# Three engines instead of two make the column one-hots of an edge-counting stage

**Profiler page.** One profiled execution on the slowest core, in us unless ns is written; L12 is line 12 of the kernel. 1 busy time (PEld: TensorE's weight loads), 2 busy tenths in 40 slices (PEclk: granted clock), 3 DMA queues, 4 the chain that ended last, 5 costly groups with the idle time before them and its releaser, 6 DMA issues. The chain is left out here.

```text
span 3926.8 us, 50824 instructions
## 1 busy us (share of the span) xinstructions
PE 2471.6 (63%) x14770; PEld 1793.8 (46%) x14771; DVE 2248.3 (57%) x6530; ACT 708.0 (18%) x1066; POOL 1752.0 (45%) x1836
## 2 busy tenths in 40 slices
PE   0786999999999926565645666653333335555543
PEld 0554666666666524444434454432323325555443
DVE  5996555555555636777756777762232334554545
ACT  0881000000000022323222333310000012222201
POOL 0220000000000047777747777727777767777720
PEclk9998999999999957777767777776666666676667
DMA  2000000000000054444434555522122124444410
GB/s 64 1 2 1 0 0 0 0 0 0 0 0 0 1 151 132 142 143 136 127 108 131 152 159 152 143 84 58 58 58 58 58 80 136 130 131 135 120 34 18
DMA packets 140010, 284.77 MB, mean 73 GB/s; under 512 B 35800, under 2 KB 78404, under 8 KB 139780
## 3 DMA queue, kind: packets, MB, share of 16 engines
q0 software_dynamic: 77760, 204.68, 18.4%
q1 hardware_dynamic: 22540, 52.95, 4.1%
q10 hardware_dynamic: 39552, 25.22, 2.1%
HBM read 255.28 MB, written 26.53 MB: 72 GB/s over the span
## 5 line engine op out<-in xcount | busy, mean ns | idle before, releaser
L947 PE MATMUL hop_ps<-parts,counts 128*128 128x384 bf16 (+1 forms) x6250 | 1019.4, 326 | 24.3 <-DVE parts L974 24.3
L1707 POOL DMA_INDIRECT t_rows<-gat_table,t_src x880 | 834.0, 948 | 346.5 <-issue 196.5
L947 PEld LDWEIGHTS hop_ps<-parts,counts 128*128 (+1 forms) x6250 | 613.1, 98 | 430.3 <-issue 31.6
L1786 PE MATMUL t_sum_ps<-t_rows,t_onehot 128*128 128x264 f32 x1760 | 513.1, 462 | 230.4 <-DVE t_rows L1847 230.4
L1786 PEld LDWEIGHTS t_sum_ps<-t_rows,t_onehot 128*128 128x128 f32 x1760 | 406.7, 235 | 325.3 <-issue 218.5
L1982 POOL DMA_INDIRECT t_rows<-rel_table_b,t_rel x440 | 417.8, 949 | 202.8 <-issue 103.6
L2106 POOL DMA_INDIRECT t_rows<-kv_table_b,t_src x440 | 415.9, 945 | 152.1 <-issue 104.5
L1354 POOL MEMSET t_stage<- 1x321 f16 x1 | 0.4, 359 | 1053.6 <-POOLq L106 1053.6
L2000 PE MATMUL t_sum_ps<-t_rows,t_onehot 128*128 128x128 f32 x880 | 158.9, 365 | 325.8 <-DMA t_rows<-rel_table_b,t_rel 325.8
L2000 PEld LDWEIGHTS t_sum_ps<-t_rows,t_onehot 128*128 128x128 f32 x880 | 155.1, 278 | 333.7 <-issue 333.7
L1847 DVE TENSOR_TENSOR t_rows<-t_rows,t_small_ps 128x256 f32<-128x256 f32 x880 | 295.5, 420 | 0.6 <-ACT t_small_ps L1735 0.6
(11 more groups left out here) (370 smaller groups left out, 2998.0 us busy)
## 6 DMA issues: line engine op xcount, KB each, us to landing
t_dst_wide<-dst_row SPq DMA_DIRECT2D x72, 576.0 KB, 4.2
t_rows<-gat_table,t_src POOLq DMA_INDIRECT x880
rel_table_b<-t_stage ACTq DMA_DIRECT2D x25, 512.0 KB, 3.8
t_rows<-rel_table_b,t_rel POOLq DMA_INDIRECT x440, 2.5
t_rows<-kv_table_b,t_src POOLq DMA_INDIRECT x440
gat_table<-t_own ACTq DMA_DIRECT2D x10, 520.0 KB, 4.2
kv_table_b<-t_fresh ACTq DMA_DIRECT2D x5, 512.0 KB, 3.0
out<-x SPq DMA_DIRECT2D x1, 1536.0 KB
```

The source lines that it names most:

```text
L947: last = nc.tensor.matmul(ps[bank][0:m, 0:PARTS * D], counts[:, k, columns], parts[old][:, k, :], start=(k == 0), stop=(k == NB - 1))
L1707: c.nc.gpsimd.indirect_dma_start(t.rows[:, slot(k), 0:FW], None, self.table, bass.IndirectOffsetOnAxis(ap=t.src[:, k:k + 1], axis=0)).then ...
L1786: c.nc.tensor.matmul(t.pa[b % 2][:, 0:RW], t.onehot[:, hot_at(k), :], t.rows[:, slot(k), :], start=(n == 0), stop=(n == len(ks) - 1)).then ...
```

**Old kernel.**

| what | value |
|---|---|
| time, median of 3 runs | 3929.28 us (3928.38 to 3933.97) |
| profiled execution: its time, its span | 3928.64 us, 3926.8 us |
| busy over the span: TensorE, VectorE, ScalarE, GpSimd | 63%, 57%, 18%, 45% |
| first and last start of a matmul of the counting | 108.3 us, 315.1 us |
| tile one-hots by VectorE (L863), median | 436 ns |
| source one-hot by VectorE (L857) | 815 ns |
| one split of the digits by VectorE (L869, L870) | 483 ns each |
| the integer copy by ScalarE (L773) | 673 ns |
| two source one-hots of neighbouring blocks, starts | 199.51 us, 207.93 us |

**Reference program.**

```python
edge_index = jnp.stack([src, dst])
deg = jnp.maximum(segment_sum(ones(dst.shape), dst, 3125), 1.0)
deg_isqrt = deg ** (-0.5)
def _L0(h, norm, src, dst):          # APPNP, h0 = h
    for _ in range(10):
        msgs = (h * norm)[src]
        agg = segment_sum(msgs, dst, 3125)
        h = agg * norm * 0.9 + h0 * 0.1
    return h
x = _layernorm(x + _L0(x, deg_isqrt[:, None], src, dst))
...
# then a GAT, a relational and a transformer layer, each with a norm
```

**Patch.** In each block GpSimd makes tiles 1, 7 and 10, ScalarE tiles 4 and 13, and VectorE the other 13. GpSimd uses the instruction that VectorE uses. Its order in a block is: tile 1, the two unpackings of the block before, tile 7, tile 10. TensorE waits on a semaphore of GpSimd for its tiles. The split of the digits stays in VectorE's order where it was, at tile 7 of the next block.

```diff
--- before.py
+++ after.py
@@ -684,7 +684,8 @@
 JH = JW // 2
 HALF = CAP // 2
 RING = 6
-BY_ACT = (3, 9, 15)
+BY_ACT = (4, 13)
+BY_POOL = (1, 7, 10)
 assert FIELDS * VARIANTS == NB and RUN * 2 ** (BITS * (FIELDS - 1)) < 2 ** 24
 
 
@@ -719,13 +720,15 @@
         total = c.sb(ctx, "cnt_total", [P, 2])
         ps = [ctx.enter_context(nc.psum_tensor(f"cnt_ps{i}", [P, 1024], f32)) for i in range(2)]
         pd, pt = c.banks(ctx, "deg_ps", 2)
-        step, made, known, src_hot, dve_hot, act_hot, apart_known, used, as_int, digits, unpacked, degrees, totalled, checked = (
-            c.sem(f"cnt_{n}") for n in ("step", "made", "known", "src_hot", "dve_hot", "act_hot", "apart_known", "used", "as_int",
+        step, made, known, src_hot, dve_hot, pool_hot, act_hot, apart_known, used, as_int, digits, unpacked, degrees, totalled, checked = (
+            c.sem(f"cnt_{n}") for n in ("step", "made", "known", "src_hot", "dve_hot", "pool_hot", "act_hot", "apart_known", "used", "as_int",
                                         "digits", "unpacked", "degrees", "totalled", "checked"))
         act_tiles = [k for b in range(NB) for n, k in enumerate(tiles_of(b)) if n in BY_ACT]
-        dve_tiles = [k for k in range(TILES) if k not in act_tiles]
+        pool_tiles = [k for b in range(NB) for n, k in enumerate(tiles_of(b)) if n in BY_POOL]
+        dve_tiles = [k for k in range(TILES) if k not in act_tiles and k not in pool_tiles]
         act_at = {k: n + 1 for n, k in enumerate(act_tiles)}
         dve_at = {k: n + 1 for n, k in enumerate(dve_tiles)}
+        pool_at = {k: n + 1 for n, k in enumerate(pool_tiles)}
         groups = [list(tiles_of(b))[h:h + HALF] for b in range(NB) for h in range(0, len(tiles_of(b)), HALF)]
         group_of = {k: (g, n) for g, ks in enumerate(groups) for n, k in enumerate(ks)}
 
@@ -747,10 +750,26 @@
                 nc.gpsimd.iota(iota_c[:, :], [[1, JW]], base=0, channel_multiplier=0,
                                allow_small_or_imprecise_dtypes=True).then_inc(made, 1)
                 nc.gpsimd.memset(one[:, :], 1.0).then_inc(made, 1)
-                for b in range(NB):
+                pool.wait_ge(known, 2)
+                pool.wait_ge(made, 3)
+
+                def column_hot(k):
+                    if k >= RING:
+                        pool.wait_ge(used, k - RING + 1)
+                    nc.gpsimd.tensor_scalar(hot[:, k % RING, :], iota_c[:, :], column[:, k:k + 1], unit[:, k:k + 1], ALU.is_equal, ALU.mult).then_inc(pool_hot, 1)
+
+                def unpack(b):
                     pool.wait_ge(digits, 2 * b + 2)
                     nc.gpsimd.tensor_copy(target(b, 3), digit(b, 3)).then_inc(unpacked, 1)
                     nc.gpsimd.tensor_copy(target(b, 4), digit(b, 4)).then_inc(unpacked, 1)
+                for b in range(NB):
+                    mine = [k for k in tiles_of(b) if k in pool_at]
+                    column_hot(mine[0])
+                    if b:
+                        unpack(b - 1)
+                    for k in mine[1:]:
+                        column_hot(k)
+                unpack(NB - 1)
 
             @block.scalar
             def _(act):
@@ -806,6 +825,8 @@
                         pe.wait_ge(src_hot, g + 1)
                         if k in act_at:
                             pe.wait_ge(act_hot, act_at[k])
+                        elif k in pool_at:
+                            pe.wait_ge(pool_hot, pool_at[k])
                         else:
                             pe.wait_ge(dve_hot, dve_at[k])
                         for h in range(2):
```

**Effect.** Run time went up by 3.2%.

The changed kernel takes 4,054.76 us (median of 8 runs) against 3,930.16 us for the kernel before; the ratio is 1.0317, with a 95% interval of 1.0306 to 1.0328. That is 124.6 us more, where I had forecast about 34.

A forecast was written before the change was run, and what follows sets the result against it. In the counting stage, a serial loop through GpSimd's tile 7 was to bound each block instead of VectorE's list: from 8.4 to some 9.8 us, +34 us over 24 blocks on 3,929, giving 3,963 us (range 3,936 to 3,990).

The forecast's parts named there:

- the side: Whole kernel: slower by over 0.2%, chance 0.80; faster by over 0.2% had 0.12, within 0.2% had 0.08.
- the price of that instruction: Counting stage, GpSimd's one-hot: priced by the cast of the same 640 elements, 0.8 to 1.3 us for tile 7.
- The prediction's loop: Counting stage, from tile 7 used through ScalarE, the splits and GpSimd's casts to TensorE's next tile 7: 9.6 to 10.1 us.
- GpSimd's two casts: Unpacking in the counting stage: 0.81 us, or 1.57 us beside a busy VectorE; 2.4 us for both in the loop.
- VectorE did turn idle: Counting stage: the ring of six lets VectorE run only to tile 12 meanwhile, so it idles; a block takes some 9.8 us.
- the order on GpSimd: Counting stage: tile 7 follows the unpacking, which needs split digits; said to decide. If digits came early: 7.7 us a block.
- VectorE's slowing beside GpSimd: Counting stage: seven VectorE one-hots took 3.38 us instead of 2.58 beside GpSimd's cast, eating most of the 0.7 us.
- the 0.7 us: Counting stage: saving per block from removing two of VectorE's 15 column one-hots, 0.37 us each.

**Why the prediction was wrong.**

The forecast had the side right and the size wrong: it said 3,963 us (3,936 to 3,990), 34 us more than before, and the kernel took 4,054.76 us, 124.6 us more.

**The main cause is the time that GpSimd takes for one one-hot, in a loop that every block has to pass.** It takes 2.51 us with VectorE idle, 2.61 us in the changed kernel. With the two casts of the unpacking, 2.15 us, three of them are 10.0 us of GpSimd's work in each block, more than the 8.46 us that a block took before. Two of the three, tiles 7 and 10, stand in the longest chain of a block, which took 13.7 us: the casts 2.1 us, the two one-hots 5.2 us, and 6.3 us from TensorE's taking tile 10 over its tiles up to 17, ScalarE's tile 4 and integer copy, and VectorE's split to the next cast. With GpSimd making half of each of its tiles, a one-hot of 1.6 us, and VectorE the other half, the kernel took 4,009.31 us: 44 of the 125 us were gone. With its unpacking moved behind its one-hots as well it took 3,949.51 us: 101 of the 125 us were gone.

**The step that failed** is the price of that instruction. The prediction took it from the cast of as many elements on the same engine (0.81 us) and put it at 0.8 to 1.3 us. A cast does take 0.72 us alone; an arithmetic instruction of GpSimd on the same 640 values takes 1.8 us with one operation and 2.5 us with two. No row of the kernel before showed such an instruction, and the range did not leave room for that. The Trainium skill, GPSIMD Engine Reference, section 4.1 (Engine selection), calls instructions with one tensor input on GpSimd roughly line-rate. The cast fits that, 0.72 us for 640 values, as long as ScalarE takes for as many (0.73 us); the one-hot does not, 2.51 us.

**A consequence of the same error** is the path. The prediction's loop ran from tile 7 over ScalarE's tile 13, its unpackings, tile 4 and the copy to the digits, and tile 10 stood outside the sum, as if made in the shadow of other work. At 0.8 us it would have been nearly so; at 2.6 us both tiles 7 and 10 are on the loop. ScalarE then stands idle for 1.9 us ahead of the second step of tile 4, until TensorE, which got tile 10 late, is through with its tiles. With half tiles and TensorE kept busy by constant matmuls (3,997.93 us) ScalarE did not wait there in most blocks, and the predicted loop was the one that ran, at 11.2 us and not 9.8 in the block that was taken apart.

**A row that was read wrongly:** GpSimd's two casts, 1.57 and 0.81 us, were taken for the same cast beside a busy VectorE and alone. Both ran beside a busy VectorE:

```profile
203.69 1.61 POOL L752 CAST counts<-odd_digits 128x640 bf16<-128x640 uint8 x1 [6.06 <-DVE odd_digits L870]
203.90 0.81 DVE L857 TENSOR_TENSOR hot_src<-iota_s,cnt_local 128x1152 bf16<-128x1152 f16 x1
```

What differs is VectorE's source one-hot. In the trace of the kernel before, the 23 casts that one ran beside took 1.60 to 1.61 us, and the other 25 whole ones 0.72 to 0.81 us, with VectorE at its column one-hots. The sum of the two casts, 2.4 us, was right all the same.

**What was right:** VectorE did turn idle (70.75 of 100 us busy), and the order on GpSimd, with the unpacking and so the split digits ahead of tile 7, is on the path. Moving the unpacking behind the one-hots alone gave 4,013.41 us, so the order is worth 40 us while the instruction is whole. Halving the instruction alone was worth 44 us. Each hides part of the other: together they gave 101 us.

**What the prediction had small:** VectorE's slowing beside GpSimd. It was said to eat most of the 0.7 us that two one-hots less would save. Two one-hots a block on GpSimd, with nobody waiting for them, made the kernel before 42.7 us slower, 3,968.93 us; that is 0.89 us for each. One more one-hot a block on VectorE itself, with ScalarE at its new tiles, cost 0.47 us (11.5 us in all). So a one-hot moved to GpSimd takes more of VectorE's time than it frees, even where nobody waits for it. The Trainium skill, Perfetto Trace Analysis, section Optimizing Scalar/DVE Operations, warns that work moved between these two may not help, since they share a port; the run agrees, 0.89 against 0.47 us. The Trainium skill, SBUF — State Buffer, section "SBUF: two separate sides", says that of a GpSimd instruction and one of VectorE that runs in a two-port mode or has two inputs in SBUF, whichever starts first holds the shared ports for its whole instruction while the other fully blocks. For VectorE's column one-hots, which have one tensor input, no such full block was measured: in 11.4 us beside four one-hots of GpSimd VectorE still started 23 of its own, where it starts 14 in 4.9 us alone; it lost 3.3 us, not 11. For its source one-hot, which has two inputs, a wait of that length was: a cast of 0.81 us took 1.61 us beside a source one-hot of 0.81 us. But there the cast, which started 0.2 us earlier, was the one that grew.

**What was not foreseen:** TensorE's clock. After the wait of 4.3 us for tile 7 it worked at 1.2 GHz, and the granted clock from 200 to 300 us fell from 0.97 to 0.75. Its tiles 10 to 17, which the longest chain passes, took 3.9 us there and 2.3 us where constant matmuls in the waits had kept the clock at 0.93; an estimate from these two is some 38 us over 24 blocks, if all of it comes back. No run shows so much. With the constant matmuls the time stayed (4,055.47 us), as GpSimd's one-hots grew from 2.61 to 3.16 us, all of the long ones beside a source one-hot of VectorE, and the matmuls themselves made TensorE late for some tiles. With half tiles the same edit, with fewer matmuls, gave 11 us (4,009.31 to 3,997.93 us). What the clock costs in the changed kernel is open between these.

**What to carry to other kernels.**

Price an instruction on another engine by a row of the same instruction on that engine; a cast is no measure for arithmetic on GpSimd (0.72 against 2.51 us here). Before work moves from VectorE to GpSimd, compare what it frees with what the neighbour costs: here 0.47 us of VectorE's time freed, 0.89 us lost. And add up the receiving engine's whole list for a block first: 10.0 us of GpSimd's work could not fit a block of 8.46 us, whatever the order.

**What the runs showed of the hardware that was not expected.**

- GpSimd with VectorE idle: a one-hot of 640 columns 2.51 us, of 320 columns 1.43 us; one operation instead of two 1.88 us; immediates instead of pointers 2.35 us; the cast 0.72 us from 8-bit and from 16-bit values alike.
- The same one-hot in busy company (means): 2.61 us in the changed kernel, 2.89 us with the unpacking moved, 3.16 us with TensorE kept busy; a half one 1.62 us in one order and 2.06 us in another in which VectorE never rests.
- What stretches GpSimd's instructions most is VectorE's source one-hot (0.81 us, two tensor inputs): a cast took 1.61 us beside one and 0.81 us beside VectorE's column one-hots; with TensorE kept busy all 44 one-hots over 2.8 us ran beside one, and the 25 that met none took at most 2.56 us.
- Beside one-hots of GpSimd, 8 of 23 column one-hots of VectorE took 0.83 us or more, two for each of GpSimd's; the others took 0.43 us as they do alone.
- TensorE's granted clock was 1.00 in the 3 us before a pause of 4 us and 0.50 in the 3 us after it; with 25 small matmuls a block in its waits it was 0.93 from 200 to 300 us.
